# TensorE products in 64- and 32-column pieces in a fused token, attention and expert kernel

**Profile.** How to read it: one execution, slowest core, us unless ns; L and a number is a source line. 1 busy time by engine, 2 the same in 40 slices (tenths; PEclk the granted TensorE clock), 3 DMA queues, 4 the chain that set the end, 5 groups by cost and what they waited for, 6 DMA issues and landing times.

```text
span 119.3 us, 2759 instructions; the slowest of 8 cores (116.7 to 119.3 us)
## 1 busy us (share of the span) xinstructions
PE 105.2 (88%) x800; PEld 57.7 (48%) x800; DVE 70.8 (59%) x221; ACT 69.2 (58%) x168; POOL 40.0 (34%) x51
## 2 busy tenths in 40 slices
PE   3959987997888798869996999997999999699992
PEld 1428867776786543444643543443434222144371
DVE  1566074086542537968849689961956598465341
ACT  4298666458675575755076776424777675446500
POOL 7441700100101072466206104700480499507500
PEclk9999999999999999985599999999999999999999
DMA  1993089940000000000000000000000000000011
GB/s 30 243 296 160 0 245 197 199 124 0 0 0 5 0 0 0 0 0 8 0 8 3 0 0 0 5 0 3 5 0 0 0 0 0 3 0 5 0 44 44
DMA packets 1758, 4.86 MB, mean 41 GB/s; under 512 B 208, under 2 KB 848, under 8 KB 1616
## 3 DMA queue, kind: packets, MB, share of 16 engines
q1 hardware_dynamic: 1744, 4.69, 15.1%
HBM read 4.43 MB, written 0.26 MB: 39 GB/s over the span
## 4 chain that ended last, share of the span: by engine, by line
PE 60%; DVE 15%; issue 9%; ACT 6%; POOL 3%; DMA 3%; DVEq 1%; ACTq 0%; POOLq 0%
PE PS L369 58%; DMA words_sb<-in_words 3%; DVE pre L1127 2%; ACT hT L812 1%; ACT square L812 1%; DVE mtok L1297 1%; DVE rw L1290 1%; PE PS L645 1%; DVE m L1295 1%; DVE rw L1288 1%; ACT gu L812 1%; POOL rstd_u L1416 1%; POOL rstd_c L1416 1%; DVE rmax L1284 1%; POOL rstd_t L1416 1%
## 5 line engine op out<-in xcount | busy, mean ns | idle before, releaser
L812 ACT ACTIVATE gring<-PS,sm 128x512 f32<-128x512 f32 x36 | 22.9, 684 | 11.7 <-PE PS L369 11.5
L369 PE MATMUL PS<-gring,w_sb 128*64 128x512 f32 x72 | 19.4, 617 | 0.6 <-DVE yacc L1316 0.6
L369 PE MATMUL PS<-idle 128*128 128x128 f16 (+2 forms) x84 | 13.2, 294 | 1.9 <-DVE idle L1051 1.9
L369 PE MATMUL PS<-xs,w_hi 128*128 128x512 f16 x36 | 13.8, 383 | 0.0
L369 PE MATMUL PS<-xs,w_lo 128*128 128x512 f16 x36 | 13.6, 379 | 0.0
L369 PEld LDWEIGHTS PS<-xs,w_hi 128*128 128x128 f16 x36 | 3.5, 96 | 12.5 <-issue 10.2
L369 PEld LDWEIGHTS PS<-idle 128*128 128x128 f16 x84 | 6.7, 103 | 5.5 <-issue 4.3
L1416 POOL TENSOR_TENSOR rstd_u<-ve_u,minus_half 128x1 f32<-128x1 f32 x3 | 1.7, 552 | 22.6 <-ACT square L812 22.6
L1227 DVE TENSOR_TENSOR probs<-PS,decay 128x512 f32<-128x512 f32 x12 | 7.9, 682 | 1.4 <-PE PS L369 1.3
L1465 POOL TENSOR_TENSOR probs<-probs,decay 128x512 f32<-128x512 f32 x4 | 5.1, 1269 | 8.9 <-ACT probs L812 8.9
L369 PE MATMUL PS<-probs,vx 128*32 128x128 f32 x128 | 7.1, 350 | 0.0
(11 more groups left out here) (200 smaller groups left out, 237.2 us busy)
## 6 DMA issues: line engine op xcount, KB each, us to landing
w_raw<-in_w SPq DMA_DIRECT2D x2, 576.0 KB, 9.2
w_sb<-in_w SPq DMA_DIRECT2D x1, 576.0 KB, 12.5
tw<-in_towerw SPq DMA_DIRECT2D x1, 544.0 KB, 6.5
ids_sb<-in_ids SPq DMA_DIRECT2D x1, 512.0 KB, 7.9
wa<-in_attnw SPq DMA_DIRECT2D x1, 470.0 KB, 5.5
words_sb<-in_words SPq DMA_DIRECT2D x1, 320.0 KB, 3.2
tw<-in_towerw SPq DMA_DIRECT2D x1, 256.0 KB, 5.4
sm<-in_small SPq DMA_DIRECT2D x1, 251.5 KB, 3.5
```

The lines of the kernel that those rows point to most:

```text
L369: return nc.tensor.matmul(o, lhsT, rhs, start=start, stop=stop, skip_group_check=True)
L812: return nc.scalar.activation(o, i, f, **kw)
```

**Starting point.**

| what | value |
|---|---|
| time, median of 3 (range) | 120.7 us (120.49 to 121.01) |
| profiled execution: span of the slowest core (core 7) | 119.3 us |
| spans of all cores | 116.7 to 119.3 us |
| TensorE products busy | 105.2 us (88%), 800 records |
| TensorE weight loads busy | 57.7 us (48%) |
| VectorE / ScalarE / GpSimd busy | 70.8 / 69.2 / 40.0 us |
| chain that ended last: TensorE / VectorE / issue / ScalarE | 60 / 15 / 9 / 6% |
| mean granted clock, core 7 / core 4 / core 5 | 0.971 / 0.986 / 1.000 |
| granted clock of core 7, 56 to 60 us | 0.53 |

**Computes.**

```python
h = tower(x)                                   # token ids -> 64 features, three message rounds
def attn(x):                                   # x = layernorm(h); heads of width 8, chunks of 128
    qkv = (x @ w_qkv).reshape(b, l, 3, 8, 8)
    scores = einsum('bhcd,bhed->bhce', q, k) * decay_mask
    o = scores @ v + (q * q_dec) @ S           # S: the state of the chunk before
    return o @ w_proj + b_proj
def ffn(x):                                    # x = layernorm(h + attn)
    shared = gelu(x @ W1s + b1s) @ W2s + b2s
    rw = softmax(x @ Wr)                       # router over 8 experts, top 2 kept
    mask = top2_weights(rw)
    hid = gelu(einsum('bsd,edf->bsef', x, W1p) + b1p)
    priv = einsum('bsef,efd->bsed', hid, W2p) + b2p
    return shared + einsum('bsed,bse->bsd', priv, mask)
```

**Change tried.** A helper splits a product over 128 weight columns in two of 64 columns each, which write the lower and the upper 64 partitions. It is used in the first feed-forward layer, for the router weights spread over the columns, for queries, keys and their taken high parts, and for the dummies around the transposes of attention and of the second normalisation. The product with the attention state becomes two of 32 columns, and the scores of half 1 are issued in pairs of heads, block by block in turn.

```diff
--- before.py
+++ after.py
@@ -368,6 +368,12 @@
             def mm(o, lhsT, rhs, start=True, stop=True):
                 return nc.tensor.matmul(o, lhsT, rhs, start=start, stop=stop, skip_group_check=True)
 
+            def by_column_halves(bank, cols, lhsT, rhs, start=True, stop=True):
+
+                for k in range(2):
+                    i = mm(PS[64 * k:64 * k + 64, bank, cols], lhsT[:, 64 * k:64 * k + 64], rhs, start, stop)
+                return i
+
             def keep_warm(bank, n, width=128, start=False, end=512):
 
                 for _ in range(n):
@@ -376,6 +382,11 @@
             def table_rows_of_words(k):
 
                 mm(PS[:, local_bank(k // 2), k % 2 * P:(k % 2 + 1) * P], htab[:, k, :], ident, start=k % 2 == 0, stop=False)
+
+            def keep_warm_by_halves(bank, n, width):
+
+                for _ in range(n):
+                    by_column_halves(bank, slice(0, width), idle[:, 0:P], idle[:, 0:width])
 
             pe.wait_ge(s("idle_ready"), 1)
             keep_warm(6, 8, 512, True)
@@ -541,8 +552,9 @@
 
                         pe.wait_ge(*score_read(0, (6, 7, 4, 5)[u]))
                     w = (W_Q, W_K)[u // 2] + u % 2 * P
-                    mm(PS[:, qk_bank(h, u), :], wa_hi[:, w:w + P], xs1[:, h, :], stop=False)
-                    mm(PS[:, qk_bank(h, u), :], wa_lo[:, w:w + P], xs1[:, h, :], start=False).then_inc(s(f"qk_mm{h}"), 1)
+                    by_column_halves(qk_bank(h, u), slice(0, QT), wa_hi[:, w:w + P], xs1[:, h, :], stop=False)
+                    by_column_halves(qk_bank(h, u), slice(0, QT), wa_lo[:, w:w + P], xs1[:, h, :], start=False
+                                     ).then_inc(s(f"qk_mm{h}"), 1)
 
             def b_take_high(h):
 
@@ -550,8 +562,8 @@
                     if h == 0:
                         pe.wait_ge(s("take_high_ready"), 1)
                     pe.wait_ge(s(f"qk_high{h}"), QK_ORDER.index(u) + 1)
-                    mm(PS[:, qk_bank(h, u), :], take_high[:, :], qk_hi[:, h, u, :], start=False
-                       ).then_inc(s(f"qk_taken{h}"), 1)
+                    by_column_halves(qk_bank(h, u), slice(0, QT), take_high, qk_hi[:, h, u, :], start=False
+                                     ).then_inc(s(f"qk_taken{h}"), 1)
 
             def b_values(h):
                 pe.wait_ge(s("wa_ready"), 1)
@@ -597,11 +609,27 @@
                 if n >= len(score_ring(h)):
                     pe.wait_ge(*score_read(h, n - len(score_ring(h))))
                 for a in range(2):
-                    chunk = slice((2 * b + a) * CH, (2 * b + a + 1) * CH)
                     for g in range(2):
-                        i = mm(PS[:, score_bank(h, n), (2 * a + g) * CH:(2 * a + g + 1) * CH],
-                               qk[32 * j:32 * j + 32, h, 2 + g, chunk], qk[32 * j:32 * j + 32, h, g, chunk])
+                        i = score_block(h, n, a, g)
                 i.then_inc(s(f"scores{h}"), 1)
+
+            def score_block(h, n, a, g):
+                b, j = n // 4, n % 4
+                chunk = slice((2 * b + a) * CH, (2 * b + a + 1) * CH)
+                return mm(PS[:, score_bank(h, n), (2 * a + g) * CH:(2 * a + g + 1) * CH],
+                          qk[32 * j:32 * j + 32, h, 2 + g, chunk], qk[32 * j:32 * j + 32, h, g, chunk])
+
+            def b_score_pair(h, n):
+
+                for k in (n, n + 1):
+                    if k >= len(score_ring(h)):
+                        pe.wait_ge(*score_read(h, k - len(score_ring(h))))
+                for a in range(2):
+                    for g in range(2):
+                        for k in (n, n + 1):
+                            i = score_block(h, k, a, g)
+                            if a and g:
+                                i.then_inc(s(f"scores{h}"), 1)
 
             def b_outputs(h, b, part=slice(0, 4)):
 
@@ -617,7 +645,9 @@
                     if j == order[-1]:
 
                         pe.wait_ge(s("sbd_ready"), h + 1)
-                        mm(PS[64:128, B_OUT, cols], sbd[:, h, b, :], qdec[:, h, b, :], start=False, stop=False)
+                        for g in range(2):
+                            mm(PS[64 + 32 * g:96 + 32 * g, B_OUT, cols], sbd[:, h, b, 32 * g:32 * g + 32], qdec[:, h, b, :],
+                               start=False, stop=False)
 
                     pe.wait_ge(*masked(h, 4 * b + j))
                     for a in range(2):
@@ -670,7 +700,8 @@
                 elif pr >= 2:
                     pe.wait_ge(s(f"m_loaded1{pr - 2}"), 1)
                 for c2 in range(C2):
-                    i = mm(PS[:, weight_bank(h, pr), c2 * P:(c2 + 1) * P], pick[:, pr, c2, :, :], mT[:, h, :])
+                    i = by_column_halves(weight_bank(h, pr), slice(c2 * P, (c2 + 1) * P),
+                                         pick[:, pr, c2, :, :].rearrange("p k d -> p (k d)"), mT[:, h, :])
                 i.then_inc(s("mb_mm"), 1)
 
             def l1(h, t):
@@ -684,8 +715,9 @@
                     pe.wait_ge(s("gelu_done"), i - 1)
                 if t == 0:
                     pe.wait_ge(s("xs2_lo"), parts_done(h))
-                mm(PS[:, l1_bank(t), :], w1_hi[:, t, :], xs2[:, h, :], stop=False)
-                mm(PS[:, l1_bank(t), :], w1_lo[:, t, :], xs2[:, h, :], start=False).then_inc(s("l1_done"), 1)
+                by_column_halves(l1_bank(t), slice(0, QT), w1_hi[:, t, :], xs2[:, h, :], stop=False)
+                by_column_halves(l1_bank(t), slice(0, QT), w1_lo[:, t, :], xs2[:, h, :], start=False
+                                 ).then_inc(s("l1_done"), 1)
 
             def l2(h, u):
 
@@ -733,11 +765,11 @@
                     i.then_inc(s("f_mm"), 1)
 
 
-            keep_warm(6, 3, 512, True)
+            keep_warm_by_halves(6, 3, 512)
             a_transposes(0, 0)
-            keep_warm(6, 2, 512, True)
+            keep_warm_by_halves(6, 2, 512)
             a_transposes(0, 1)
-            keep_warm(6, 5, 512, True)
+            keep_warm_by_halves(6, 5, 512)
             b_queries_keys(0)
             b_values(0)
             b_later_queries(0)
@@ -763,10 +795,10 @@
             b_values(1)
             b_scales(1)
             b_later_queries(1)
-            keep_warm(2, 4, 256, True, 256)
+            keep_warm_by_halves(2, 4, 256)
             c_transposes(0)
             b_take_high(1)
-            keep_warm(2, 6, 256, True, 256)
+            keep_warm_by_halves(2, 6, 256)
 
 
             l1(0, 0)
@@ -779,9 +811,9 @@
             before_l1 = {8: [lambda: b_outputs(1, 1)], 10: [lambda: b_project(1)], 14: [lambda: c_transposes(1)],
                          16: [lambda: c_router(1)]}
             before_l2 = {
-                0: [lambda: b_scores(1, 2), lambda: b_scores(1, 3)],
-                1: [lambda: b_scores(1, 4), lambda: b_scores(1, 5)],
-                2: [lambda: b_scores(1, 6), lambda: b_scores(1, 7), lambda: b_outputs(1, 0)],
+                0: [lambda: b_score_pair(1, 2)],
+                1: [lambda: b_score_pair(1, 4)],
+                2: [lambda: b_score_pair(1, 6), lambda: b_outputs(1, 0)],
                 3: [lambda: c_mask_transpose(0)],
                 4: [lambda: c_weights(0, 0)],
                 5: [lambda: c_weights(0, 1)],
```

**Estimate beforehand.** The prediction took TensorE to bound the feed-forward stage. It summed 3.3 us from shape gaps, minus 0.9 us lost to VectorE's routing chain, plus 0.8 us from attention to 3.2 us saved: 117.5 us, from 115.6 to 119.8.

**Outcome.** The edit cost 1.3% of the run time.

The kernel became slower: 122.15 us (121.93 to 122.60) against 120.86 us for the kernel before, a ratio of 1.0126 (95% interval 1.0069 to 1.0183). The forecast was 117.5 us, from 115.6 to 119.8.

What follows compares the result with a forecast made beforehand.

Steps and rivals of the forecast that it cites:

- The gaps between the shapes (0.18 us a round): Feed-forward stage: each switch between 128-column fp16 and 64-column fp32 products loses 0.09 us; both gaps go, 18 times, 3.3 us.
- Doubling the number of products costs nothing: Products split in 64-column halves: paired halves run side by side on the array, so twice as many add no time.
- halves that do not overlap (136 us): 512-column products: each half's start costs 0.22 us, 72 add 15.5 us, giving 136 us; slower by over 0.5%: chance 0.10.
- Of 3.3 us saved in the feed-forward rounds, 0.9 us lost to VectorE's routing chain: From 95 to 103 us, and once near 80 us, TensorE waits for VectorE's routing; 0.9 us of 3.3 us taken off.
- TensorE as the limit: Feed-forward stage: bound by TensorE, as the chain of waits runs through it in pieces of 13.87 and 6.52 us.
- The attention part (0.8 us): Attention with its dummies, state product and transposes: 0.8 us less, estimated from 0.09 us gaps at some nine switches.
- The clock stays as it is: Slowest core: the clock's drop to about half near 56 to 60 us was assumed to stay.

**Why the prediction was wrong.**

**Main cause.** The change made TensorE faster in a stretch whose end VectorE sets, and made TensorE wait there instead. Two things followed. VectorE's four normalisations of half 1 fell beside two long GpSimd operations and not one, and lengthened from 1.95 us to 3.07 us; with this all that was gained elsewhere was lost, and a core at full clock takes 116.9 us with and without the change. And TensorE's wait for the second routing mask grew from 0.44 us to 1.62 us, after which half of the cores fell to half clock near 103 us, which costs a core about 1.2 us; the slowest core sets the time, and it now had three such stretches (120.6 us) where it had two (119.3 us). That is most of the 1.3% by which the kernel became slower. With the wait filled with dummy products and nothing else, the late stretches were gone and the kernel took 1.002 of the time of the kernel before. With GpSimd's two operations held back behind the normalisations, it took 0.983 of it, 1.7% less than before.

**The gaps between the shapes (0.18 us a round).** The forecast took the time lost where TensorE passes between 128-column and 64-column products as 0.09 us each way. Right in kind, and too small: a round went from 1.98 to 1.72 us, 0.26 us less. The page TensorEngine Tiling (Array Packing) of the Trainium skill says, in its section Key Properties, that changing the tiling mode drains the engine. The trace agrees: 0.31 us from the last fp16 product to the first fp32 pass with a change of shape, 0.22 us without.

**Doubling the number of products costs nothing.** Right. Two halves of a 512-column product start 0.22 us after the pair before them, as a whole one did. The way to a slower kernel that the forecast had named, halves that do not overlap (136 us), did not occur; the kernel became slower by waits and clock, which it had not named.

**Of 3.3 us saved in the feed-forward rounds, 0.9 us lost to VectorE's routing chain.** This is the step that failed. The saving was counted round by round, and only the rounds beside the chain were taken off. On the full-clock core 6 the time to the first mask shrank by 0.23 us, between the two masks it grew by 1.10 us, and behind them, where TensorE does set the end, it shrank by 0.70 us. The forecast had read TensorE as the limit off the long pieces of TensorE on the chain of waits before the change, of which these two lie on core 6 before its second mask (start us, us, what):

```profile
65.51 10.03 PE PS L369 x96
...
78.91 6.06 PE PS L369 x44
```

But VectorE was only a little behind there: TensorE waited 1.7 us between 70 and 112 us before the change, and 4.4 us after it. Between the masks stand nine rounds, each up to 0.26 us shorter, 2.3 us in all by that count. Even with GpSimd held back in both kernels, so that no normalisation meets it, the way from mask to mask is 20.70 us without the change and 20.43 us with it, 0.27 us less. From the router's scores to the second mask VectorE takes 11.2 us in both kernels, and the rounds beside it only end sooner and wait: that is the wait of 1.62 us, which holding GpSimd back left as it was. Up to the first mask VectorE's last operations follow a product of TensorE and keep their length; that product came only 0.23 us sooner, as TensorE began the stage 0.17 us later (65.68 us against 65.51 us) and waited 0.29 us in it for VectorE's masked scores.

**GpSimd took no part in the forecast.** The trace of before already had one normalisation of 1.19 us among others of 0.31 us, and a GpSimd operation beside it. Holding GpSimd back brought the four to 1.22 us in the changed kernel (from 3.07 us) and to 1.07 us in the kernel before (from 1.95 us). The first is worth 2.9% of the time, the second 0.4%; the difference is what the change loses by this collision and by what follows from it. With GpSimd held back on both sides the change is worth about 1.3% (0.983 against 0.996).

The same sign stands all along the second mask's routing, before the change too. The same operation for the first mask and for the second, and GpSimd at the second (changed kernel, core 6):

```profile
76.51 0.16 DVE L1320 TENSOR_TENSOR rw<-rw,rmax 128x32 f32<-128x32 f32 x1
...
95.11 1.16 DVE L1320 TENSOR_TENSOR rw<-rw,rmax 128x32 f32<-128x32 f32 x1
```

```profile
93.52 2.69 POOL L1512 TENSOR_TENSOR yacc<-yacc,g 128x512 f32<-128x512 f32 x2
96.17 1.27 POOL L1503 TENSOR_TENSOR locd<-locd,mb 128x512 f32<-128x512 f32 x1
```

Five routing operations that take 0.9 us in all for the first mask take 5.2 us for the second before the change and 5.5 us after it, each beside a GpSimd operation. So much of the chain that TensorE waits for may itself be time lost to GpSimd. No run holds GpSimd back there, so what that would give is not shown.

**The attention part (0.8 us).** With the feed-forward products put back to 128 columns, the rest of the change took 0.996 of the kernel before (0.993 to 0.999), some 0.5 us, less than the 0.8 us put on it.

**The clock stays as it is.** Wrong. The early stretches at half clock, from 52 to 68 us, are hardly more frequent than they were: the mean clock is 0.982 before the change, 0.981 with the feed-forward products put back and 0.980 with the wait filled, both without late stretches. The late ones, which begin behind the wait for the second mask, are new: none of eight cores before, four of eight after, five of eight with the dummies around the transposes put back to whole width, none with the feed-forward part put back, none with the wait filled. What the dummies look like does not matter; filling the wait of 1.62 us removes the late stretches.

**What stays open.** With GpSimd held back the wait of 1.62 us is still there, yet only one core of eight had a late stretch, and no core three in all. That edit also removed two waits of 0.50 and 0.95 us near 86 us, and shifted all that follows. No run separates the two. So a late stretch was seen only with the wait of 1.62 us, but the wait alone does not bring it on every time. Nor does a run say why none of 24 cores kept its full clock there, where 18 of 80 did before the change. How much of the 2.9% is the VectorE chain and how much the clock was not timed apart; between cores with two half-clock stretches the difference is 1.8 us (119.2 against 117.4 us), and the rest goes with the slowest core's having two of them and not three.

**What to carry to other kernels.**

A chain of waits that runs through one engine for 10 us does not say that the engine is the limit there: look at how long the next engine's chain is between two marks that both must pass, and count a saving only up to that length. Before an engine is made faster, look in the trace for operations of one shape with very different lengths (0.31 and 1.19 us here); they can show a collision, and how many there are may change when anything shifts. And where TensorE gets time to wait, ask what its clock will do afterwards: fill the wait, or shorten what it waits for.

**What the runs showed of the hardware.**

- 64-column fp16 halves of a product with 512 moving columns, issued in turn to the two halves of the array, keep a pace of 0.22 us a pair, that of one whole product.
- A VectorE operation on 128x64 fp32 elements that takes 0.31 us alone took 1.17 to 1.3 us when it met a GpSimd operation on 128x512 elements (1.27 us), and four such in a row can meet two of them. Small routing operations (128x32 elements) of 0.16 to 0.19 us took 0.8 to 1.2 us beside GpSimd operations of 1.27 us.
- Stretches of 3 to 4 us at half clock (1.2 GHz instead of 2.4 GHz) followed a wait of 1.62 us, 0.27 us of work and a second wait of 0.51 us on four of eight cores, on five of eight in another kernel with nearly the same waits (1.62 and 0.55 us), and on one of eight in a third, with the same two waits but without two others some 15 us earlier; with waits of 0.44 and 0.51 to 0.55 us there was none. One such stretch cost a core's span about 1.2 us.
